# TensorE's loop over groups of four sorted tiles, written out in two mixture-of-experts layers

**Trace summary.** How to read it: one execution, slowest core, us unless ns; L and a number is a source line. 1 busy time by engine, 2 the same in 40 slices (tenths; PEclk the granted TensorE clock), 3 DMA queues, 4 the chain that set the end, 5 groups by cost and what they waited for, 6 DMA issues and landing times. The chain is left out here.

```text
span 1244.9 us, 26788 instructions
## 1 busy us (share of the span) xinstructions
PE 1004.3 (81%) x8476; PEld 764.5 (61%) x8477; DVE 777.9 (62%) x1797; ACT 562.5 (45%) x1379; POOL 565.2 (45%) x717
## 2 busy tenths in 40 slices
PE   4887958887678999705999728889987969999997
PEld 3666847786447777705999613456555648887443
DVE  4576744444947999582555365455663737886876
ACT  2362313343237777262344226556651258885110
POOL 1373735566735677270101163566761237773200
PEclk9996979998879999557999958889998979997999
DMA  3364248873232112196777230000001000000000
GB/s 118 102 176 146 98 155 289 302 258 122 81 110 58 46 55 58 45 361 215 255 254 253 103 108 21 1 1 1 1 1 50 3 15 23 26 24 8 17 25 26
DMA packets 73531, 124.84 MB, mean 100 GB/s; under 512 B 15849, under 2 KB 44707, under 8 KB 73443
## 3 DMA queue, kind: packets, MB, share of 16 engines
q1 hardware_dynamic: 65859, 103.00, 25.2%
q0 software_dynamic: 7584, 20.72, 4.9%
HBM read 53.00 MB, written 24.64 MB: 62 GB/s over the span
## 5 line engine op out<-in xcount | busy, mean ns | idle before, releaser
L317 ACT ACTIVATE xnT<-bank 128x256 f32<-128x256 f32 (+1 forms) x112 | 41.5, 382 | 74.8 <-PE bank L306 73.9
L2986 POOL DMA_DIRECT2D l_results<-keep x23 | 12.5, 544 | 135.9 <-DVE keep L3089 135.9
L3361 PE MATMUL bank<-l_weights,room 128*128 x552 | 65.0, 273 | 4.4 <-DVE room L3389 2.8
L3349 PE MATMUL bank<-room,xnT 128*128 128x128 bf16 x1104 | 67.6, 223 | 0.0
L3349 PEld LDWEIGHTS bank<-room,xnT 128*128 128x128 bf16 x1104 | 65.8, 100 | 0.3
L1883 POOL TENSOR_TENSOR l2x_probs<-l2x_probs,l2x_inverse 128x333 f32<-128x333 f32 x64 | 49.1, 790 | 27.6 <-DVE l2x_inverse L1790 27.5
L2792 PE MATMUL bank<-room,l0r_placed 128*128 128x128 bf16 x936 | 61.4, 224 | 0.0
L3361 PEld LDWEIGHTS bank<-l_weights,room 128*128 128x128 bf16 x552 | 52.6, 98 | 12.4 <-issue 5.5
L2792 PEld LDWEIGHTS bank<-room,l0r_placed 128*128 128x128 bf16 x936 | 58.3, 101 | 0.6
L2577 PE MATMUL bank<-l0f_x_high,l_weights 128*128 128x256 bf16 x256 | 45.0, 298 | 12.4 <-PEq L2762 6.7
L1632 ACT ACTIVATE l2x_probs<-bank,l2x_neg_max 128x333 f32<-128x333 f32 x64 | 34.1, 537 | 42.6 <-DVE l2x_neg_max L1772 37.3
(11 more groups left out here) (446 smaller groups left out, 3133.4 us busy)
## 6 DMA issues: line engine op xcount, KB each, us to landing
xnT<-l_weights SPq DMA_DIRECT2D x23, 1024.0 KB, 5.0
l0r_placed<-l_weights SPq DMA_DIRECT2D x39, 512.0 KB, 3.8
l0w_staging<-in_L_ffn_weights SPq DMA_DIRECT2D x16, 480.0 KB, 3.7
l_weights<-in_L_ffn_weights SPq DMA_DIRECT2D x16, 384.0 KB, 3.2
room<-in_L_ffn_weights SPq DMA_DIRECT2D x12, 512.0 KB, 6.4
room<-l_rows SPq DMA_DIRECT2D x39, 128.0 KB, 3.2
l_results<-room POOLq DMA_DIRECT2D x39, 128.0 KB, 2.7
xnT<-in_L_ffn_weights SPq DMA_DIRECT2D x8, 512.0 KB, 8.0
```

The costliest lines, as they stand in the source:

```text
L317: act.activation(self.chip.xnT[:, :, span(t, P)], bank[:, 0:DIM].rearrange("p (k n) -> p k n", k=KD), ACT.Copy).then_inc(self.copied, 1)
L3349: last = pe.matmul(h_bank[u][:, m * P:(m + 1) * P], placed.parts[w][:, u, at:at + P], x[:, u, k, :], start=(s == 1), stop=(s == PARTS * KD))
L3361: last = pe.matmul(bank[:, 2 + u, 0:DIM], h[:, u, c * P:(c + 1) * P], expert_part(split[:, w, :, :], e, KD * hidden_width + c * DIM, DIM), ...
```

**Timings so far.**

| | before |
|---|---|
| time, median of 3 runs | 1243.75 us (1240.2 to 1245.64) |
| time of the profiled execution, and its span | 1246.71 us, 1244.9 us |
| TensorE matmul (PE): busy, share of the span | 1004.3 us, 81% |
| weight loads (PEld) | 764.5 us, 61% |
| VectorE, ScalarE, GpSimd | 777.9, 562.5, 565.2 us |
| hardware DMA queue (q1) | 103.00 MB, 25.2% of 16 engines |
| instruction queues (q8, q14) | 0.79 and 0.33 MB, 0.3% and 0.1% |
| L2792 (up, layer 0) and L2804 (down, layer 0) | 61.4 and 32.8 us busy |
| L3349 (up, layer 1) and L3361 (down, layer 1) | 67.6 and 65.0 us busy |

**Computes.**

```python
def _L0_ffn_ref(x, gate_w, gate_bias, w1, w3, w2, sw1, sw3, sw2):
    ...
    scores = jax.nn.softmax((xt @ gate_w.T).astype(jnp.float32), axis=-1)
    _, idx = jax.lax.top_k(scores + gate_bias, TOPK)            # 2 of 8
    ...
    for e in range(N_EXPERTS):
        gate_e = jnp.sum(jnp.where(idx == e, weights, 0.0), axis=1)
        h = jax.nn.silu(xt @ w1[e].T) * (xt @ w3[e].T)          # up, 256 -> 2 x 256
        y = y + gate_e[:, None] * (h @ w2[e].T)                 # down, 256 -> 256
    ...

def _L1_ffn_ref(input_features, centroids, ln_g, ln_b, w1, b1, w2, b2):
    ...
    eid = jnp.argmax(aff, axis=-1)                              # 1 of 8
    ...
    for e in range(E):
        h = jax.nn.relu(xln @ w1[e] + b1[e])                    # up, 256 -> 1024
        ffn = ffn + onehot[:, e:e + 1] * (h @ w2[e] + b2[e])    # down, 1024 -> 256
    out = x + alpha * ffn
    ...
```

**Change tried.**

`tensor_loop` goes through the groups in a Python loop, so that all groups are written out for TensorE, in both layers. The group's number is then a constant in the waits and in the place that the expert numbers are read from. The expert numbers themselves stay in registers. The loops of the other engines stay as they are.

```diff
@@ -3015,7 +3015,8 @@
                     due = list(self.experts(mybir.EngineType.PE, self.AHEAD * i + first - self.behind, len(here) - first))
                 if q >= first:
                     self.later(lambda i, q: down(i, q, due.pop(0)), i, q)
-        steps(pe, self.groups, step)
+        for i in range(self.groups):
+            step(i)
         due = list(self.experts(mybir.EngineType.PE, self.n - self.behind, self.behind))
         self.left_over(lambda i, q: down(i, q, due.pop(0)))
```

**Estimate beforehand.** TensorE was taken to bound the sorted tiles, with transfers limiting layer 0's gain: about 10 us there plus layer 1's 1.6 us, some 11.5 us in all, gave 1232 us, range 1227 to 1243 us 8 times in 10.

**Effect.** New time over old: 0.9965, so close to no change.

Over 20 runs of each kernel the median went from 1245.66 to 1241.98 us; the ratio is 0.9965, with a 95% interval of 0.9948 to 0.9981. The change is faster by 0.35%, about 4 us, where about 12 us were forecast. The profiled execution took 1241.87 us, its span 1240.0 us.

A forecast was written before the change was run, and what follows sets the result against it.

The forecast's parts named there:

- That TensorE sets the pace of the sorted tiles, and its stops lie on the path: Sorted tiles, both layers: TensorE sets the pace; everything after a layer waits for its last tile, so stops cost time.
- That the stop belongs to the loop and not to the reading of the numbers: Before each group's first down product in layer 0: loop causes the 1.72 us stop, seven times, 11.9 us in all.
- The sum: Stops removable in both layers: 11.9 + 1.1 + 1.6 = 14.6 us at most, some 11.5 us expected after transfers.
- That the transfers would hold a pass of four tiles at 9.3 us: Layer 0's loop passes: transfers need 0.87 x 10.7 = 9.3 us, TensorE alone 9.0; passes of 9.3 to 9.6 expected.
- The rival, that the fetching of the written-out code would stop TensorE for 1.5 us in each of 12 groups: Code fetches over busy DMA engines add 18 us, ending about 1247 us; chance of slower by over 0.5%: 0.07.

**Why the prediction was wrong.**

The cause of the measured outcome is that the change left the real cost in place. TensorE stopped in each of layer 0's groups because it read four expert numbers into registers between two products, and that load took longer than the work already queued ahead of it. Writing the groups out shortened the load from about 2.3 to 1.86 us, and so the stop from 1.7 to 1.0 us, which is the gain of about 4 us; it did not take the load away. With the read cut from four numbers to one and the loop kept (three of four tiles then use another tile's expert, so this is no kernel to use), the kernel was 18.1 us faster (1226.9 us against 1244.96), and the stop was gone. That the time of 1241.98 us still lies in the stated range of 1227 to 1243 us is owed to the range's width, as the mechanism behind it did not hold.

Point by point:

- **That TensorE sets the pace of the sorted tiles, and its stops lie on the path,** was right. What the sorted tiles saved, the end saved too: 4.1 us by layer 1's last product and 4.1 us by the end, in a second pair of profiles. With one number read and the groups written out, TensorE was busy for all of 12 us in windows of layer 0.
- **That the stop belongs to the loop and not to the reading of the numbers** was the step that failed. It rested on the last group, which was already written out, reads numbers and has no stop. But that group reads three numbers, not four, and it reads them when the layer's transfers have nearly run out (the DMA engines were busy for 0.12 of the time at 276 to 277 us, and for 0.87 at 204 to 216): its load took 0.96 us, against 2.38 us in the loop. So the comparison changed three things at once. Taken one by one, cutting the copies of layer 0's up weights from 512 to 32 KB a tile took 0.6 us off a load of four written out and 1.0 to 1.2 us in the loop; writing the loop out took off 0.3 to 0.4 us; and with the small copies a load of three was 0.2 to 0.3 us shorter than one of four. The prediction also had a stop in hand that pointed away from the loop: in the loop's first pass it was 1.12 us, near the 1.0 us that are left with no loop.
- **The sum** of 14.6 us at most, some 11.5 us expected, was therefore too large: it took the whole stop of 1.7 us as removable, and 0.7 us of it went. Layer 0's eight passes gave 4.5 and 3.4 us in two pairs of profiles, for 10 us forecast, and layer 1 gave 0.6 and 0.8 us between its first and its last down product, for 1.6 us forecast.
- **That the transfers would hold a pass of four tiles at 9.3 us** was wrong too, though it did not come into play, as passes took about 10 us. With one number read per group the passes took 8.85 us, and the transfers then ran at a share of 1.00 to 1.02 and 354 to 360 GB/s, against 0.87 and 305 GB/s before. A share of 0.87 beside an engine that stops was not a requirement at a fixed rate: the rate rose with what was asked.
- **The rival, that the fetching of the written-out code would stop TensorE for 1.5 us in each of 12 groups,** did not show at that size: no group's stop grew by so much, though the instruction queue moved 64 packets in place of 48. A stop of 0.6 us in layer 0's first group is not the change's: that group was written out before too, and a second profile of the kernel before has one of 0.89 us there. One group, at 232 us, read for 2.17 and 2.62 us in the two profiles of the change and stopped for 1.31 and 1.76 us, longer than the others; whether its code came late, no run shows.

The Trainium skill, in "Runtime: NRT & Kernel Launch", section "Instruction fetch mechanics", says that a taken branch to code outside the two pages being held forces a fetch before execution goes on, and that this is one reason why kernels prefer unrolling. The trace shows no stop from it here: with the loop kept and one number read, no pass of layer 0 has a stop. The same section gives about 200 ns per register for register loads, speaking of those that the runtime injects; four of them would be 0.8 us, an estimate. The kernel's own load of four took 1.0 us in layer 1, and medians of 1.86 to 2.29 us in layer 0, and the measurement decides.

What stays open is why the loop's load in layer 0 is some 0.3 to 0.4 us longer than the written-out one (medians of 2.29 and 2.14 us in two profiles of the loop, 1.86 us in both of the written-out groups). With small copies, and in layer 1, the difference is gone, and with one number the medians are 0.44 and 0.30 us. The loop's first pass, the same code reached without the branch back, loaded in 1.79 us in both profiles, and the later ones in 2.13 to 2.56 us. That points to the way back, but the transfers differed as well (a share of 0.84 during the first pass's load and 0.97 during the second's), so it is not shown. Nor is it shown what in layer 0's transfers lengthens a load of four, as layer 1 loads four in 1.00 us beside transfers with a share of 0.78, and one number took 0.30 us at a share of 1.00. Nor was a version tried that reads each tile's number by itself and computes the right result.

**What to carry to other kernels.**

Before a loop is written out to remove a stop, look for the instruction that sits at the stop, sequencer instructions included: here a register load of about 2 us stood there, and cutting it to one number was worth 18 us where writing the loop out was worth about 4. When a written-out copy of the same code shows no stop, check what else differs in it, as the count of values read and the traffic around it, before the loop is blamed. And read at once only as many numbers into registers as the work already queued on the engine can hide.

**What the runs showed of the hardware that was not expected.**

- A read of four expert numbers costs very differently by engine: 0.31 us on SyncE and 1.86 us on TensorE at the same moment (199.6 and 199.5 us of the profile after). On TensorE, with the groups written out, one number took 0.30 us, four took 1.0 us in layer 1 and 1.86 us in layer 0.
- At these loads TensorE's sequencer was only 1.1 to 1.2 us ahead of the end of its matmuls (199.5 and 200.67 us after, 201.2 and 202.27 us before): that much of a load was hidden, and the rest, and 0.3 to 0.4 us more, was idle time.
- The loop's branch back took 0.22 us on TensorE's queue before the stop at 203.99 us of the kernel before, and it was done 1.2 us ahead of the load: it stood in the part of the queue that is hidden.
- The releaser named by the profile changed from "issue" to GpSimd when the stop became shorter, while the cause stayed the same; GpSimd's operand had been ready since 199.07 us, 2.6 us before the product that was said to wait for it.
